# First cross-attention of a perceiver kernel: the four column groups of a tile's context summed on VectorE before one output product

**Trace summary.** The page is one execution under the profiler, slowest core; times in us unless marked ns, Lnnn a source line. Parts: engine busy times, 40 slices in busy tenths (PEclk is TensorE's granted clock), DMA queues, the critical chain, the costliest instruction groups (busy, mean ns, idle before and its releaser), DMA issues. The chain is left out here.

```text
span 2409.0 us, 77500 instructions
## 1 busy us (share of the span) xinstructions
PE 2064.3 (86%) x25699; PEld 1576.2 (65%) x25738; DVE 1639.0 (68%) x5609; ACT 1425.0 (59%) x3599; POOL 459.1 (19%) x1078
## 2 busy tenths in 40 slices
PE   5999999997979998999999999995556035699999
PEld 3777777775734677999999999994134014445454
DVE  4888888886766326878778778776988978631311
ACT  4888888886743216556555555554777577532322
POOL 2555555552302820000000000000000020000000
PEclk9999999998989999999999999997987555899999
DMA  3322222220013906655655655551000000100000
GB/s 89 84 76 81 76 80 75 77 69 4 0 29 76 208 2 142 133 115 108 132 117 108 128 120 109 124 120 50 0 1 0 0 2 3 50 5 5 9 4 13
DMA packets 260844, 158.08 MB, mean 66 GB/s; under 512 B 40816, under 2 KB 256768, under 8 KB 258304
## 3 DMA queue, kind: packets, MB, share of 16 engines
q1 hardware_dynamic: 260736, 156.65, 27.9%
HBM read 135.34 MB, written 21.23 MB: 65 GB/s over the span
## 5 line engine op out<-in xcount | busy, mean ns | idle before, releaser
L1194 ACT ACTIVATE c_PR<-c_PR,c_nmx 128x257 f32<-128x257 f32 x512 | 252.7, 496 | 69.6 <-DVE c_nmx L1241 69.6
L1237 DVE CUSTOM_DVE_ANT_0 c_PR<-c_b,c_MB 128x257 f32<-128x257 f32 x512 | 194.9, 423 | 125.6 <-PE c_b L1119 118.8
L683 ACT ACTIVATE a_PR<-a_SM,a_nmx 128x257 f32<-128x257 f32 x512 | 253.3, 499 | 4.0 <-POOL a_XL L459 3.6
L1130 PE MATMUL c_b<-c_PT,c_C 32*128 32x128 f32 x8192 | 238.3, 272 | 3.1 <-DVE c_PT L1254 2.1
L1130 PEld LDWEIGHTS c_b<-c_PT,c_C 32*128 32x128 f32 x8192 | 232.0, 187 | 7.1 <-issue 3.4
L1119 PE MATMUL c_b<-c_cT,c_QP 128*128 128x257 f32 x1024 | 230.6, 383 | 0.8 <-ACT c_QP L1187 0.8
L730 DVE CUSTOM_DVE_ANT_0 a_SM<-a_bs,a_MB 128x257 f32<-128x257 f32 x512 | 187.9, 423 | 62.6 <-PE a_bs L551 39.6
L1119 PEld LDWEIGHTS c_b<-c_cT,c_QP 128*128 128x128 f32 x1024 | 191.8, 190 | 31.2 <-issue 2.1
L1254 DVE STREAM_TRANSPOSE c_PT<-c_PR 128x256 f32<-128x256 f32 x512 | 181.4, 412 | 0.0
L1199 ACT ACTIVATE c_OT<-c_b 128x512 f32<-128x512 f32 x128 | 76.4, 597 | 167.7 <-PE c_b L1130 167.7
L1087 POOL TENSOR_TENSOR c_XL<-quarter,c_PR 128x16 f32<-128x16 f32 x128 | 27.6, 216 | 660.5 <-DVE c_PR L1249 660.5
(11 more groups left out here) (501 smaller groups left out, 4760.9 us busy)
## 6 DMA issues: line engine op xcount, KB each, us to landing
c_C<-in_ctx_dram SPq DMA_DIRECT2D x512, 128.0 KB, 3.1
a_C<-in_ctx_dram SPq DMA_DIRECT2D x128, 128.0 KB, 2.1
ctxT_dram<-a_cT SPq DMA_DIRECT2D x128, 128.0 KB, 1.9
f_RWB<-f_rw_dram SPq DMA_DIRECT2D x32, 512.0 KB, 10.2
c_cT<-ctxT_dram SPq DMA_DIRECT2D x128, 128.0 KB, 3.2
a_MK<-in_mask_Bx1xSxS_bk_dram SPq DMA_DIRECT2D x128, 32.1 KB, 1.9
X<-in_x_dram SPq DMA_DIRECT2D x4, 512.0 KB, 6.3
g_h<-in_L_ffn_h_w_dram SPq DMA_DIRECT2D x2, 1024.0 KB, 6.9
```

Of the source, the lines that this page charges most:

```text
L683: nc.scalar.activation(PR[:, 1 - par, hg, :], SM[:, 1 - par, hg, :], ACT.Exp, bias=nmx[:, 1 - par, hg:hg + 1], accum_out=den[:, 1 - par, h ...
L1130: last = nc.tensor.matmul(banks[:, h, 0:P], C[rows, b, kb, :], PT[rows, b, kb, :, :], start=(kb == 0), stop=(kb == NKB - 1), tile_position ...
L1194: nc.scalar.activation(PR[:, b, hg, :], PR[:, b, hg, :], ACT.Exp, bias=nmx[:, b, hg:hg + 1], scale=SCALE, accum_out=den[:, b, hg:hg + 1]). ...
L1237: nc.vector.tensor_tensor_reduce(PR[:, b, hg, :], banks[:, hg, 0:SK], MB[:, :], 1.0, NEG1, ALU.add, ALU.max, mx[:, b, hg:hg + 1]).then_inc ...
```

**Timings so far.**

| | us |
|---|---|
| median of 3 runs | 2410.74 |
| lowest, highest | 2408.39, 2415.09 |
| the profiled execution: its time | 2410.74 |
| the profiled execution: its span | 2409.0 |

**Computes.**

```python
def _L0_xattn_ref(queries, keys, values, mask, Wq, bq, Wk, bk, Wv, bv, Wo, bo):
    q = split_heads(queries @ Wq + bq)
    k = split_heads(keys @ Wk + bk)
    v = split_heads(values @ Wv + bv)
    scores = jnp.einsum('bhqd,bhkd->bhqk', q, k) / jnp.sqrt(jnp.float32(HD))
    scores = jnp.where(mask, jnp.float32(-1000000000000000.0), scores)
    attn = jax.nn.softmax(scores, axis=-1)
    ctx = jnp.einsum('bhqk,bhkd->bhqd', attn, v)
    ctx = ctx.transpose(0, 2, 1, 3).reshape(b, sq, d)
    return ctx @ Wo + bo

x = x + _L0_xattn_ref(_layernorm(x, axis=-1), ctx_1024, ctx_1024, mask_Bx1xSxS2_bk1, ...)
```

**Change tried.** VectorE sums the four column groups of OM into a new buffer OC (128x128) with one tensor_reduce, in the step r % 4 == 2. TensorE then makes one product of OC with wo in place of four of OM, in the step r % 4 == 3, followed by the product of LT with VB as before. The addition to X and the statistics move from r % 4 == 2 to r % 4 == 3, the waits that guard the buffers move with them, and the pipeline ends one step later.

```diff
--- before.py
+++ after.py
@@ -335,6 +335,7 @@
         PT = sb("a_PT", [P, 2, 4, 2, P])
         RS = sb("a_RS", [P, 2, P])
         OM = sb("a_OM", [P, 2, 4, BPT, SQ])
+        OC = sb("a_OC", [P, P])
         head4 = sb("a_head4", [D, 4])
         bmask = sb("a_bmask", [P, BPT])
         warm = sb("a_warm", [P, 1])
@@ -359,6 +360,7 @@
         rd_ok, m2_ok, x2_ok = sem("a_rd_ok"), sem("a_m2_ok"), sem("a_x2_ok")
         pt_ps, pt0_ev, pt1_ev = sem("a_pt_ps"), sem("a_pt0_ev"), sem("a_pt1_ev")
         av_ps, r_ps, r_ev, om_ok = sem("a_av_ps"), sem("a_r_ps"), sem("a_r_ev"), sem("a_om_ok")
+        oc_ok = sem("a_oc_ok")
         l_ps, l_ev, y_ps, y_ev, xb_ok = sem("a_l_ps"), sem("a_l_ev"), sem("a_y_ps"), sem("a_y_ev"), sem("a_xb_ok")
 
         def loads(sp):
@@ -541,8 +543,8 @@
                 wait(pe, kl_cp, g + 1)
                 wait(pe, qb_ok, g + 1)
                 wait(pe, s_mx, 4 * g)
-                if s.r % 4 == 3:
-                    wait(pe, y_ev, s.fours(-7) + 1)
+                if s.r % 4 == 0:
+                    wait(pe, y_ev, s.fours(-8) + 1)
                 if s.r % 4 == 2:
                     wait(pe, l_ev, s.fours(-6) + 1)
                 wait(pe, r_ev, g - 2)
@@ -599,16 +601,14 @@
                     nc.tensor.matmul(b_s[1][:, SPARE:SPARE + SQ],
                                      XL[:, (r - 5) // 4 % 2, :, :, :], sh.fold[:, :],
                                      start=True, stop=True).then_inc(l_ps, 1)
-                if r % 4 == 2 and s.on(6):
-                    wait(pe, om_ok, 4 * s.fours(-6) + 4)
-                    wait(pe, l_ev, s.fours(-6) + 1)
-                    pe.wait_ge(vb_in[(r - 6) // 4 % 2], s.values)
+                if r % 4 == 3 and s.on(7):
+                    wait(pe, oc_ok, s.fours(-7) + 1)
+                    wait(pe, l_ev, s.fours(-7) + 1)
+                    pe.wait_ge(vb_in[(r - 7) // 4 % 2], s.values)
                     if s.on(0):
                         wait(pe, s_mx, 4 * g + 1)
-                    tp = (r - 6) // 4 % 2
-                    for h in range(4):
-                        nc.tensor.matmul(b_s[0][:, SPARE:SPARE + D], OM[:, tp, h, :, :], wo_s[:, :],
-                                         start=(h == 0), stop=False)
+                    tp = (r - 7) // 4 % 2
+                    nc.tensor.matmul(b_s[0][:, SPARE:SPARE + D], OC[:, :], wo_s[:, :], start=True, stop=False)
                     nc.tensor.matmul(b_s[0][:, SPARE:SPARE + D], LT[:, :, :], VB[:, tp, :], start=False, stop=True
                                      ).then_inc(y_ps, 1)
                 if s.on(1):
@@ -624,7 +624,7 @@
                 s = Step(g, r, B)
                 s.tile, s.fours = tile, fours
                 s.ctx = 16 * (fours(2) + 1)
-                s.values = 16 * (1 + (g - 6) // 8)
+                s.values = 16 * (1 + (g - 7) // 8)
                 step(s)
 
             turn(0, 0, 16)
@@ -637,9 +637,9 @@
                     s = Step(8 * j + r, r, B)
                     s.tile, s.fours = 2 * j + r // 4, lambda lag, j=j, r=r: 2 * j + (r + lag) // 4
                     s.ctx = 32 * j + 16 * ((r + 2) // 4 + 1)
-                    s.values = 16 * j if r < 6 else 16 * j + 16
+                    s.values = 16 * j if r < 7 else 16 * j + 16
                     step(s)
-            for g in range(B - 8, B + 3):
+            for g in range(B - 8, B + 4):
                 one(g, g % 8, g // 4, lambda lag, g=g: (g + lag) // 4)
 
         @block.scalar
@@ -738,7 +738,13 @@
                     nc.vector.tensor_tensor(LT[:, :, :], bcast(b_s[1][:, SPARE:SPARE + SQ], 1, BPT),
                                             bcast(bmask[:, :], 2, SQ), ALU.mult).then_inc(l_ev, 1)
                 if r % 4 == 2 and s.on(6):
-                    t = s.fours(-6)
+                    t, tp = s.fours(-6), (r - 6) // 4 % 2
+                    wait(dve, om_ok, 4 * t + 4)
+                    wait(dve, y_ps, t)
+                    nc.vector.tensor_reduce(OC[:, :], OM[:, tp, :, :, :].rearrange("p h b q -> p (b q) h"), AX.X, ALU.add
+                                            ).then_inc(oc_ok, 1)
+                if r % 4 == 3 and s.on(7):
+                    t = s.fours(-7)
                     wait(dve, y_ps, t + 1)
                     wait(dve, xb_ok, t + 1)
                     nc.vector.tensor_tensor(sh.X[:, ds(t, 1), :], sh.X[:, ds(t, 1), :],
@@ -758,14 +764,14 @@
                 if s.on(2):
                     wait(dve, av_ps, g - 1)
                     wait(dve, r_ev, g - 1)
-                    wait(dve, y_ps, s.fours(-2) - 1)
+                    wait(dve, oc_ok, s.fours(-2) - 1)
                     nc.vector.tensor_tensor(OM[:, (r - 2) // 4 % 2, :, (r - 2) % 4, :],
                                             b_vo[:, 2 * D:2 * D + P].rearrange("p (h q) -> p h q", h=4),
                                             RS[:, par, :].rearrange("p (h q) -> p h q", h=4), ALU.mult).then_inc(om_ok, 1)
 
             turned(0, 0, 0)
             turned(1, 1, 0)
-            run(dve, step, 3)
+            run(dve, step, 4)
             dve.wait_ge(y_ev, NT)
```

**Outcome.** The kernel needs nearly the same time, 0.13% more.

| | before | after |
|---|---|---|
| median of 20 runs, us | 2411.11 | 2414.48 |
| lowest, highest | 2408.33, 2415.09 | 2412.05, 2419.26 |
| span of the profiled execution | 2409.0 | 2413.9 |

The ratio is 1.0013, with a 95% interval of 1.0007 to 1.0019: slower by 0.13%, where 0.58% faster was forecast. In the 400 us from 100 to 500 us of the span, TensorE's matmuls went from 397.95 us busy to 384.00, and VectorE from 323.46 to 346.48. So the work was moved as planned; the time was not gained.

A forecast was written before the change was run, and what follows sets the result against it. The prediction took TensorE to bound the first cross-attention. From 2410.7 us it subtracted 21.6 us for removed matmul instructions and added 8 us for TensorE waiting on the late cT copy: 2397 us, range 2388 to 2407.

The forecast's parts named there:

- TensorE was the limit, and six instructions fewer are worth 0.67 us a tile: First cross-attention: TensorE busy all of each step; six of eight output-product instructions removed, 0.112 us each, 21.6 us over 32 tiles.
- The length of the sum: VectorE's added sum per tile: 686 ns by an equal-sized reduction, near 0.61 us as spacing because VectorE's operations overlap.
- The way in which it comes back: In the sum's step the cT copy ends 0.2 to 0.3 us late, TensorE's key projection waits: 8 us given back.
- The strongest way to the other side: Sum's 128-element stride makes it 1.4 us; cT copy 1.0 us late per tile, about 2420 us; slower outcomes had chance 0.06.
- the outcomes within 0.3%: Whole-kernel time within 0.3% of before, neither faster nor slower; chance 0.12, against 0.82 for faster and 0.06 for slower.

**Why the prediction was wrong.**

**The main cause.** The sum on VectorE took 1.07 us in each tile, not the 0.69 us forecast, and delayed TensorE by 0.56 us, which gave back most of the 0.67 us that the six dropped matmul instructions saved. With the sum alone left out the kernel took 2392.2 us, against 2414.5 us with it and 2411.1 us before. The step that holds the output product took 3.94 us without the sum and 4.50 us with it.

**TensorE was the limit, and six instructions fewer are worth 0.67 us a tile: right, but for small losses beside it.** The step with the product took 4.61 us before. Without the sum it takes 3.94 us, 0.67 us less. In the first cross-attention that is 32 x 0.67 = 21.4 us; the stage in the run without the sum was 17.7 us shorter (543.8 us before, 526.1 us, from the kernel's first VectorE operation to the first of the next stage, so with the setup). Part of the difference went at the end of the loop over eight steps: the product now stands in the last of them, and that step took 4.25 us where its like in mid-loop took 3.94, 0.31 us more; before, the plain step there took 3.71 against 3.50, 0.21 us more. Eight steps, two tiles, took 31.18 us before, 31.12 us with the change and 30.00 us without the sum, so the saving was 0.59 us a tile and not 0.67.

**The length of the sum: this is the step that failed.** It was priced at 0.69 us, by another reduction over 128x512 f32 in the trace of before that read its elements side by side. This one reads elements 128 apart, and took 1068 ns. With the four groups laid out side by side the same sum took 686 ns and the kernel 2404.2 us, 10.3 us less; its stage was 12.9 us shorter than before (530.9 against 543.8 us), where 13.6 had been forecast. Two lines of the profile before, groups of VectorE by shape, already told of a cost in reading at a stride, and were not used:

```profile
L141 DVE TENSOR_REDUCE fold<-ident 128x32 f32<-128x128 f32 x1 | 0.4, 373 | 9.6 <-POOL ident L134 9.6
L144 DVE TENSOR_REDUCE quarter<-ident 128x4 f32<-128x128 f32 x1 | 0.3, 275 | 0.0
```

Both read the same 128 elements of the identity. The first adds elements 32 apart, the second neighbours: 373 against 275 ns, 0.77 ns for each element more. (They also differ in the number of results, 32 against 4, so by themselves they only hint.) For 512 elements that is 0.39 us on top of 0.69 us, an estimate of 1.08 us, close to the 1.07 us that the sum took.

The Trainium skill, in "SBUF — State Buffer", section "Door 1: The DMA port swizzle", in the note on SBUF "cachelines", says that an access that crosses to a new 16-byte line pays a penalty. The trace agrees: four f32 in one line summed at 686 ns, four in four lines at 1068 ns, and a write of 128 columns, 284 ns in runs of 32 neighbours, took 385 ns with 16 bytes from one element to the next.

**The way in which it comes back: right in kind, its size failed with the sum's length.** The forecast was that the cT copy, pushed behind the sum, reaches the key projection 0.2 to 0.3 us late, for 8 us in all. The mechanism is the one in the trace. With the true length of the sum the stall is 0.55 us, 17 us over 31 tiles; with the sum at 686 ns it was 0.82 - 0.65 = 0.17 us (the distances from the scores to the key projection, with the sum and in a plain step), a little below what was forecast. The strongest way to the other side had been named as a strided read that makes the sum slow. It put 1.4 us on it and 2420 us; the truth lay between, at 1.07 us and 2414.5 us. That fell among the outcomes within 0.3%, which had been given a chance of 0.12.

**Placing the sum elsewhere helps only in part.** In a run with the sum moved behind the writing of OM it no longer delays the cT copy, and the kernel took 2404.9 us. But it then delays VectorE's first score operation by 0.42 us, and the output product waits for that one. The step still held 0.27 us of waiting. So at 1.07 us the sum is longer than the slack at either place: 0.42 us from the end of the cT copy to the key projection, and 0.47 us of idle time ahead of the first score operation, in a plain step of before.

**What remains.** By the two profiles, the stage of the first cross-attention took 543.8 us before and 543.1 us after, so saving and stall nearly cancel there. The 3.4 us between the two medians lie outside it: the stages behind it took 4.8 us longer in the one profiled execution of each. The code of those stages is the same but for its place. The profiles show where most of it goes. The first line is a wait of the profile before, 553 to 902 us, the second the same wait in the profile after, 553 to 904 us, both in the self-attention that follows (total, times, longest; the line numbers differ by the lines that the change added). The third stands in the timeline after, in the second cross-attention, and has no like before.

```profile
DVE b_mx L1446 <- issue: 2.4, 13, 0.2
DVE b_mx L1452 <- issue: 5.2, 12, 0.7
971.39 1.39 PE L1136 MATMUL c_b<-c_PT,c_C 32*128 32x128 f32 x39 [0.93 <-issue]
```

"issue" is time in which the engine waited for nothing that the profile shows. VectorE stood 2.8 us longer in this way, and TensorE followed: two steps of self-attention in its loop took 6.42 us instead of 6.20. At the second place VectorE's next operation came about 2 us late. The 5.2 us stand in all three kernels with the sum on VectorE (also with the sum placed last, and with the groups side by side); they are 2.4 us where four products were kept and only moved by a step, a kernel that took 2410.2 us like the one before, and 1.9 us with the sum left out. The second standstill is in all four kernels that make one product in place of four, with the sum or without, and not in the one that keeps four. No run changed the program of one engine without changing its work, so why the engines stand there stays open. It also means that the right length for the sum would not have made the forecast of 2397 us come true: with the sum at 686 ns the kernel took 2404.2 us, 7 us above it, though its stage came out close to the forecast.

**What to carry to other kernels.**

Price a VectorE operation by a row with the same access pattern, not just the same shape and operation: here a stride in what was read made 1.07 us out of 0.69 us, and that turned a gain of about 6 us (2404.2 against 2410.2) into a loss of 3 (2414.5 against 2411.1). When work goes from a limiting engine to one with slack, compare its length with the idle time ahead of the next thing that the limiting engine takes from it (here 0.42 to 0.47 us), at every place where it could stand; the busy share of the engine (81% before the change) does not tell that. Lay out a buffer for the reader that comes late and blocks, even if its writer gets slower: four writes of 0.10 us more for each tile, where nothing waited for them, bought 0.38 us in the sum, where TensorE waited, and the kernel became 10.3 us faster on the same amount of VectorE work.

**What the runs showed of the hardware.**

A tensor_reduce over 128x512 f32 in SBUF, four elements for each of 128 results, took 1068 ns with 512 bytes between the elements it adds and 686 ns with neighbours. A tensor_tensor writing 128x128 f32 took 284 ns in runs of 32 neighbours and 385 ns with 16 bytes from one element to the next. In unchanged code behind the changed stage, VectorE's waits for nothing that the profile shows came to 2.4 us in the kernel before and 5.2 us in the kernel after.
